# Three of four branch statistics moved, in pieces of eight batches, into the steps of the delta rule

**Profiler page.** The page is one execution under the profiler, slowest core; times in us unless marked ns, Lnnn a source line. Parts: engine busy times, 40 slices in busy tenths (PEclk is TensorE's granted clock), DMA queues, the critical chain, the costliest instruction groups (busy, mean ns, idle before and its releaser), DMA issues. The chain is left out here.

```text
span 1462.5 us, 28502 instructions
## 1 busy us (share of the span) xinstructions
PE 1165.1 (80%) x9292; PEld 693.0 (47%) x9292; DVE 1022.2 (70%) x1670; ACT 713.1 (49%) x2152; POOL 362.5 (25%) x404
## 2 busy tenths in 40 slices
PE   3996748477503994799999977888888779999998
PEld 2663413355402773455555542333333245666667
DVE  4443459244395588578787766999999847677776
ACT  1334436233422352588888866666666424223320
POOL 0332310671000000000000003888888900000000
PEclk9996559555555995699999998999999989999999
DMA  3000269322110010000000013000000000000000
GB/s 97 0 0 13 34 230 299 102 55 54 50 39 6 2 40 19 1 0 0 0 0 0 0 69 105 1 1 0 0 0 0 0 1 1 8 8 7 7 7 22
DMA packets 66778, 46.73 MB, mean 32 GB/s; under 512 B 38177, under 2 KB 61857, under 8 KB 66209
## 3 DMA queue, kind: packets, MB, share of 16 engines
q1 hardware_dynamic: 61490, 40.35, 9.5%
q10 hardware_dynamic: 5088, 3.55, 0.7%
q0 software_dynamic: 144, 2.10, 0.3%
HBM read 35.49 MB, written 6.29 MB: 29 GB/s over the span
## 5 line engine op out<-in xcount | busy, mean ns | idle before, releaser
L1333 ACT ACTIVATE exp_scores<-p_score,neg_score_max 128x128 f32<-128x128 f32 x512 | 182.7, 387 | 10.2 <-DVE neg_score_max L1386 10.2
L1570 PE MATMUL p_slots_in<-logits,x_slots_in 128*128 128x512 f32 x256 | 133.9, 614 | 30.1 <-ACT x_slots_in L1635 22.5
L1839 ACT ACTIVATE exp_t<-p_comb 128x512 f32<-128x512 f32 x128 | 76.5, 597 | 166.3 <-PE p_comb L1798 166.3
L1807 PEld LDWEIGHTS p_y<-slots_out,exp_t 128*128 128x128 f32 x1024 | 130.8, 192 | 38.3 <-issue 30.9
L1562 PE MATMUL p_logit<-phi_t,x_slots_in_t 128*128 128x512 f32 x256 | 135.4, 618 | 1.1 <-ACT x_slots_in_t L1606 0.5
L1796 PE MATMUL p_comb<-x_t,phi_t 128*128 (+1 forms) x256 | 131.1, 594 | 1.9 <-POOL slot_sel L1786 1.9
L1807 PE MATMUL p_y<-slots_out,exp_t 128*128 128x128 f32 x1024 | 131.2, 275 | 0.0
L1521 POOL TENSOR_TENSOR logits<-logits,slot_max 128x2048 f32<-128x2048 f32 x32 | 116.6, 3642 | 53.6 <-DVE neg_expert_max L1659 30.4
L1659 DVE TENSOR_REDUCE neg_expert_max<-logits 128x32 f32<-128x2048 f32 x32 | 119.2, 3725 | 0.0
L1531 POOL TENSOR_TENSOR logits<-logits,dispatch_sums 128x2048 f32<-128x2048 f32 x32 | 116.6, 3646 | 0.0
L1333 ACT ACTIVATION_READ_ACCUMULATOR exp_scores<-p_score,neg_score_max 128x1 f32 x512 | 115.8, 226 | 0.0
(11 more groups left out here) (250 smaller groups left out, 2230.5 us busy)
## 6 DMA issues: line engine op xcount, KB each, us to landing
toeplitz<-in_fir_taps SPq DMA_DIRECT2D x16, 1024.0 KB, 10.4
kt_qt_b<-qkv SPq DMA_DIRECT2D x32, 128.0 KB, 2.0
expert_w<-in_expert_w SPq DMA_DIRECT2D x1, 4096.0 KB, 14.2
x_res<-in_x SPq DMA_DIRECT2D x4, 512.0 KB, 11.3
scratch_blocks<-diag_blocks SPq DMA_DIRECT2D x32, 64.0 KB, 1.8
low<-scratch_blocks SPq DMA_DIRECT2D x1, 2048.0 KB, 7.9
scratch_inv<-inv POOLq DMA_DIRECT2D x1, 2048.0 KB, 6.7
inv_blocks<-scratch_inv SPq DMA_DIRECT2D x128, 16.0 KB, 1.7
```

The source lines that it names most:

```text
L1333: ins = act.activation(e[:, u, h, :], p_s[k][:, j * S:(j + 1) * S], ACT.Exp, bias=nmx[:, u, h:h + 1], accum_out=sm[:, u, h:h + 1])
L1570: mm = pe.matmul(p_x[q][:, :], xs[:, (v - USE) % 2, :], lg[:, (v - USE) % NL, 512 * q:512 * q + 512], start=False, stop=True, skip_group_c ...
L1807: mm = pe.matmul(p_y[u][:, j * D:(j + 1) * D], ec[:, u, k, j * S:(j + 1) * S], g.yt[:, k, :], start=k == 0 and j == 0, stop=k == ET - 1, s ...
```

**Starting point.**

- time, median of 3 runs: 1463.48 us (1462.03 to 1464.18)
- the profiled execution, own time: 1464.74 us
- span of the profiled execution: 1462.5 us
- PE busy: 1165.1 us, 80%
- DVE busy: 1022.2 us, 70%
- ACT busy: 713.1 us, 49%
- POOL busy: 362.5 us, 25%
- delta rule, 269 to 397 us: PE busy 96.19, DVE 48.44, ACT 46.44, POOL 50.14 us; PEclk 0.50
- branch statistics, 397 to 454 us: PE busy 0.00, DVE 55.38, ACT 15.45 us; PEclk 0.50
- first 106 us of the gate, 454 to 560 us: PE busy 89.44, DVE 68.02, ACT 45.15 us; PEclk 0.87
- transfer of the mask: 4 pieces of 512.0 KB, 6.1 us from issue to landing (median)

**Computes.**

```python
delta_out, _S = _delta_rule_chunkwise(tp(q), tp(k), tp(v_direct), jnp.transpose(beta, (0, 2, 1)))
delta_out = tp(delta_out)
local_short = _fir(v_direct, firs)
local_long = _fir(v_direct, firl)

def _stats(x):
    mean = jnp.mean(x, -1, keepdims=True)
    var = jnp.var(x, -1, keepdims=True)
    am = jnp.mean(jnp.abs(x), -1, keepdims=True)
    l2 = jnp.linalg.norm(x, axis=-1, keepdims=True)
    return jnp.concatenate([mean, var, am, l2], -1)

stats = jnp.concatenate([_stats(t) for t in (local_short, local_long, delta_out, v_direct)], -1)
hs_exp = jnp.broadcast_to(hs[:, :, None, :], (b, l, NH, hs.shape[-1]))
gin = jnp.concatenate([hs_exp, stats], -1)
logits = jax.nn.gelu(gin @ gW1 + gb1, approximate=False) @ gW2 + gb2
```

**Modification.**

`delta_rule` gets twelve units of work, one for each group of eight batches of the short, long and value branches. Unit w belongs to steps 3w to 3w + 2: ScalarE squares the piece (128 x 1024) in step 3w behind its other work of that step, and VectorE does the sum, the sum of magnitudes and the sum of squares in steps 3w, 3w + 1 and 3w + 2, one reduction in each, behind the masked grams. ScalarE's and VectorE's steps are all written out now, 36 of them; the loops of the other engines stay. `branch_statistics` keeps the delta branch alone, and the tail over all four. The transfer of the mask is still started there. The statistics' tiles are allocated ahead of `delta_rule`.

```diff
--- before.py
+++ after.py
@@ -562,6 +562,8 @@
 def delta_rule(nc, io, g):
     R = NCH
     LAST = B + NCH - 2
+    GB = 8
+    UNITS = 3 * B // GB
 
     def there(b):
         return not isinstance(b, int) or 0 <= b < B
@@ -590,6 +592,17 @@
         r_mm, z_done, y_mm, y_done, zeros, vzeros = (
             m.sem(n) for n in ("r_mm", "z_done", "y_mm", "y_done", "zeros", "v_zeros"))
         rest_zero = m.sem("rest_zero")
+        squares = m.sb("branch_squares_a", [128, 2, GB, D])
+        sq_done, sq_used = m.sem("early_sq_done"), m.sem("early_sq_used")
+        kinds = g.stats[:, :, :, :].rearrange("p b h (a k) -> p (b h) a k", k=4)
+
+        def unit(w):
+
+            n, source = divmod(w, 3)
+            r = slice(GB * n, GB * n + GB)
+            a = (0, 1, 3)[source]
+            x = (g.short[:, r, :], g.long[:, r, :], g.qkv[:, r, 2 * D:3 * D])[source]
+            return a, slice(GB * NH * n, GB * NH * n + GB * NH), x
         inv_in = [m.sem(f"inv_in{v}") for v in range(R)]
         skew = g.skew
 
@@ -717,10 +730,16 @@
                         for n in range(NCH):
                             act.activation(y[rows(n), (v - n) % R, :, :],
                                            p_y[rows(n), 0:D].rearrange("p (h d) -> p h d", h=NH), ACT.Copy).then_inc(y_done, 1)
+                    w = s // 3
+                    if s % 3 == 0 and w < UNITS:
+                        if w >= 2:
+                            act.wait_ge(sq_used, w - 1)
+                        act.activation(squares[:, w % 2, :, :], unit(w)[2], ACT.Square).then_inc(sq_done, 1)
 
                 act.sem_inc(taken, 1)
                 act.wait_ge(zeros, 2)
-                steps(act, step)
+                for s in range(B + R):
+                    step(s, s % R, s // R)
 
             @block.vector
             def _(dve):
@@ -739,20 +758,33 @@
                         after(dve, out_done, s - R + 1)
                         dve.tensor_tensor(ntp[:, v, :, :], p_g[:, :, 0:2 * S],
                                           bc(g.trimask.unsqueeze(1), [128, NH, 2 * S]), ALU.mult).then_inc(ntp_done, 1)
-
-                steps(dve, step)
+                    w, kind = divmod(s, 3)
+                    if w < UNITS:
+                        a, n, x = unit(w)
+                        by_batch = lambda t: t.rearrange("p (b h) -> p b h", h=NH)
+                        if kind == 0:
+                            dve.tensor_reduce(by_batch(g.s1[:, a, n]), x.rearrange("p b (h d) -> p b h d", d=DH), AX.X, ALU.add)
+                        elif kind == 1:
+                            dve.tensor_reduce(by_batch(kinds[:, n, a, 2]), x.rearrange("p b (h d) -> p b h d", d=DH), AX.X,
+                                              ALU.add, apply_absolute_value=True)
+                        else:
+                            dve.wait_ge(sq_done, w + 1)
+                            dve.tensor_reduce(by_batch(g.s2[:, a, n]),
+                                              squares[:, w % 2, :, :].rearrange("p b (h d) -> p b h d", d=DH),
+                                              AX.X, ALU.add).then_inc(sq_used, 1)
+
+                for s in range(B + R):
+                    step(s, s % R, s // R)
 
 
 
 def branch_statistics(nc, io, g):
     N = B * NH
     with Memory(nc) as m:
-        sq = [g.qkv[:, :, 0:D], m.sb("branch_squares", [128, B, D])]
-        s1, s2 = m.sb("branch_sum", [128, 4, N]), m.sb("branch_sumsq", [128, 4, N])
-        sq_done, sq_used, dve6, sum_done, l2_done = (
-            m.sem("br_sq_done"), m.sem("br_sq_used"), m.sem("dve6"), m.sem("br_sum_done"), m.sem("l2_done"))
-        branches = [g.short, g.long, g.delta, g.qkv[:, :, 2 * D:3 * D]]
-        heads = [x[:, :, :].rearrange("p b (h d) -> p b h d", d=DH) for x in branches]
+        sq = m.sb("branch_squares", [128, B, D])
+        s1, s2 = g.s1, g.s2
+        sq_done, dve6, sum_done, l2_done = m.sem("br_sq_done"), m.sem("dve6"), m.sem("br_sum_done"), m.sem("l2_done")
+        heads = g.delta[:, :, :].rearrange("p b (h d) -> p b h d", d=DH)
         kinds = g.stats[:, :, :, :].rearrange("p b h (a k) -> p (b h) a k", k=4)
         with nc.Block() as block:
             @block.sync
@@ -765,12 +797,7 @@
 
             @block.scalar
             def _(act):
-                for a in range(4):
-
-                    if a >= 2:
-                        act.wait_ge(sq_used, a - 1)
-                    act.activation(sq[a % 2][:, :, :], branches[a][:, :, :],
-                                   ACT.Square).then_inc(sq_done, 1)
+                act.activation(sq[:, :, :], g.delta[:, :, :], ACT.Square).then_inc(sq_done, 1)
 
                 act.wait_ge(sum_done, 1)
                 act.activation(kinds[:, :, :, 3].rearrange("p n a -> p a n"), s2[:, :, :], ACT.Sqrt).then_inc(l2_done, 1)
@@ -778,14 +805,13 @@
             @block.vector
             def _(dve):
                 step = Steps(dve, dve6)
-                for a in range(4):
-                    step.mark(dve.tensor_reduce(s1[:, a, :].rearrange("p (b h) -> p b h", h=NH), heads[a], AX.X, ALU.add))
-                    step.mark(dve.tensor_reduce(kinds[:, :, a, 2].rearrange("p (b h) -> p b h", h=NH), heads[a], AX.X,
-                                                ALU.add, apply_absolute_value=True))
-                    dve.wait_ge(sq_done, a + 1)
-                    dve.tensor_reduce(s2[:, a, :].rearrange("p (b h) -> p b h", h=NH), sq[a % 2][:, :, :].rearrange("p b (h d) -> p b h d", d=DH),
-                                      AX.X, ALU.add).then_inc(sq_used, 1)
-                dve.wait_ge(sq_used, 4)
+                a = 2
+                step.mark(dve.tensor_reduce(s1[:, a, :].rearrange("p (b h) -> p b h", h=NH), heads, AX.X, ALU.add))
+                step.mark(dve.tensor_reduce(kinds[:, :, a, 2].rearrange("p (b h) -> p b h", h=NH), heads, AX.X,
+                                            ALU.add, apply_absolute_value=True))
+                dve.wait_ge(sq_done, 1)
+                step.mark(dve.tensor_reduce(s2[:, a, :].rearrange("p (b h) -> p b h", h=NH),
+                                            sq[:, :, :].rearrange("p b (h d) -> p b h d", d=DH), AX.X, ALU.add))
                 step.wait()
                 dve.sem_inc(sum_done, 1)
                 mean = kinds[:, :, :, 0].rearrange("p n a -> p a n")
@@ -1930,8 +1956,9 @@
             inverses_and_filters(nc, io, g)
             g.skew = m1.sb("delta", [128, B + NCH, D])
             g.delta = g.skew[:, 0:B, :]
+            g.stats = m1.sb("branch_stats", [128, B, NH, 16])
+            g.s1, g.s2 = m1.sb("branch_sum", [128, 4, B * NH]), m1.sb("branch_sumsq", [128, 4, B * NH])
             delta_rule(nc, io, g)
-            g.stats = m1.sb("branch_stats", [128, B, NH, 16])
             g.mask = g.qkv[:, :, D:2 * D].bitcast(I32)
             g.mbias, g.valid = m1.sb("mask_bias", [128, B, S], BF16), m1.sb("any_key", [128, B])
             g.xw = [m1.sb(n, [128, D]) for n in ("xwq", "xwk", "xwv", "xwo")]
```

**Effect.** The edit saved 2.5% of the run time.

The kernel with the change takes 1425.22 us (median of 4, 1424.81 to 1427.72) against 1463.83 us (median of 4, 1462.03 to 1464.61): the ratio is 0.9746, with a 95% interval of 0.9734 to 0.9758. The forecast was 1424.0 us, 1420 to 1429.

What follows compares the result with a forecast made beforehand. VectorE alone was taken to bound the statistics stage, behind a barrier, and a ring of waits the delta rule: 1463.5 - 39.0 - 1.2 = 1423.3 us, with a little kept back 1424.0 us, range 1420 to 1429.

Steps and rivals of the forecast that it cites:

- term of the wrong sign: Delta rule: written-out steps start the masked grams 0.20 us after z, against 0.25 looped; 24 looped steps could give 1.2 us.
- the nine that leave: Statistics stage: nine of twelve back-to-back VectorE reductions, 4.33 us each, leave the span, 9 x 4.33 = 39.0 us.
- The moved work is free: Delta rule: a 1.1 us reduction fits VectorE's 2.19 us idle, a 0.9 us square ScalarE's 1.73; the ring should not lengthen.
- The way in which it could have failed: Delta rule: reductions slowed to 3.3 us make z 1.1 us late in 35 steps, 1464 to 1467 us; slower: chance 0.02.
- The mask's transfer stayed hidden: Statistics stage: the mask's transfer lands well inside the shorter stage, which still lasts about 18 us.
- The 0.7 us held back: Delta rule steps: a little kept back for ScalarE or code loading coming late, taking 1423.3 to 1424.0 us.

**Why the prediction was right, with one term of the wrong sign.**

**The stage had one bound, and it was the sum.** The prediction took the statistics stage as twelve reductions in a row on VectorE behind a barrier, with the gate's first matmul waiting for all, and priced the nine that leave at 9 x 4.33 = 39.0 us. The stage shrank from 56.64 to 17.71 us, by 38.93. This is the main cause of the 38.6 us that the medians show. It is in proportion too: with three of the nine moved and six put back the kernel took 1451.53 us, 26.3 more than with all nine moved, and its stage was 26.0 us longer, for 6 x 4.33 = 26.0. The Trainium skill, "VectorE: DVE Perf Modes", in the section on the TRN2 errata, gives a VectorE operation out of SBUF 58 cycles and one cycle an element at 0.96 GHz; an estimate by it is 4.33 us for 4096 elements and 1.13 us for 1024. The traces agree with both, read as the distance between neighbours (4.33 and 1.13 us), while the single records are longer (4.41 and 1.21 us), as the same section says of a single operation.

**The moved work is free because the ring waits elsewhere.** The prediction said that a reduction of about 1.1 us fits into 2.19 us of VectorE's idle time ahead of z, and a square of 0.9 us into 1.73 us of ScalarE's. The reduction was recorded at 1.21 us and left 0.96 us idle; the square was 1.06 us and left 0.72 to 0.75. VectorE's busy time in the delta rule rose by 41.2 us, and with the moved work left out the stretch from the first z to the mask's issue was no shorter (128.4 us, against 128.2 with it). A ring without z in it sets the step: the masked grams, then TensorE's matmuls for the next grams, `p_rest` and the outputs, and the masked grams again (334.26, 335.63, 336.80 and 337.23, 338.00 us in the kernel after). Even with a second reduction in every step, which took VectorE's idle time to zero, the kernel took 1426.83 us, 1.6 more by the medians, for 36 x 1.13 = 41 us of work, and the middle steps stayed at 3.74 to 3.75 us.

**The way in which it could have failed did not come.** It was that reductions would run three times as long beside GpSimd. They took 1.21 us up to 334 us, with GpSimd at work beside them, and 1.21 us in the rest, and GpSimd's own products took 393 ns against 394 before. The Trainium skill, "SBUF — State Buffer", in "Who interferes with whom", says that on this chip a `tensor_reduce` never contends with GpSimd for the port pair; the trace agrees.

**The written-out steps cost 1.0 to 1.3 us, where the prediction had them give 1.2.** This is the step that failed, by its sign. It was argued that masked grams start 0.20 us behind z in a written-out step against 0.25 us in the loop. The 0.20 us came from steps 0 to 3, which have no outputs to wait for. The last steps of the same trace, written out already and with outputs, had 0.43 us and were 3.74 us long, and they were the ones to read:

```profile
373.55 0.29 DVE L734 TENSOR_TENSOR z_rest<-delta,p_rest 128x128 f32<-128x128 f32 x1 [2.09 <-PE p_rest L669]
373.97 1.23 DVE L740 TENSOR_TENSOR masked_grams<-p_grams,const 128x1024 f32<-128x1024 f32 x1
377.28 0.29 DVE L734 TENSOR_TENSOR z_rest<-delta,p_rest 128x128 f32<-128x128 f32 x1 [2.09 <-PE p_rest L669]
```

With the steps written out and nothing moved, the same 0.43 and 3.74 us appeared, with ScalarE's loop kept or not. The distance to z was the wrong measure as well: 0.11 of the 0.18 us between 0.25 and 0.43 are a z that starts earlier (0.09 in place of 0.20 us after the signal of `p_rest`), and z is not in the ring (ScalarE's results that hang on it were ready 0.68 us before TensorE came to them). The other 0.07 us are the cause. The masked grams wait for two signals. In three looped steps of four a register instruction carries the early wait and the masked grams carry the late one, for the outputs, and start 0.02 us after that signal. In a written-out step an instruction that only waits (0.02 us long) stands ahead of the masked grams and carries the late wait, and they start 0.09 us after the signal. That is 0.07 us more in each of 18 looped steps that the change wrote out, 1.3 us. With the early wait dropped (z's wait had covered it already), the masked grams carried the late one, the written-out step was 3.67 us long and the stretch from the first z to the mask's issue 1.6 us shorter. The kernel then took 1423.43 us, 1.8 less by the medians, though the 95% intervals of the two ratios overlap. The Trainium skill, "Runtime: NRT & Kernel Launch", in "Instruction fetch mechanics", says that a taken branch whose target lies outside the pages at hand forces a fetch, and names this as one reason why kernels prefer full unrolling where possible. Here no such cost shows: a step took 3.67 us written out and 3.67 to 3.69 us in the loop, where the masked grams carried the late wait.

**The mask's transfer stayed hidden.** Its four pieces land 6.1 us after their issue, and the shorter stage lasts 17.7 us. The clock granted to TensorE was 0.50 in the delta rule and the statistics and 0.95 behind them, before and after alike.

The total came within 1.2 us of the forecast of 1424.0 us, and some of that is luck. The term of the wrong sign is worth up to 2.5 us. The 0.7 us held back for ScalarE or code loading coming late covered part of it. And the stretch behind the statistics, whose code is unchanged, was 1.9 us shorter in the profiled execution, which is the size by which executions differ there.

Open: whether putting the late wait last, with both kept, would give back the 0.07 us a step as dropping the early one did; why the time from the last z to the mask's issue differs between 4.1 and 4.7 us in kernels whose code there is the same; why the masked grams of a single step start late in some executions (0.24 us after the signal once in the kernel before, 0.46 us once with the moved work left out); and where the 1.3 us lie between the medians with the moved work and without it, if they are more than scatter.

**What to carry to other kernels.**

A stage in which one engine works alone behind a barrier is worth the sum of what it holds (here 38.93 us for 39.0); a neighbouring stage in which that engine waits for a ring of others can take the work for nothing, if it is cut into pieces shorter than the idle time in one turn of the ring and its inputs are ready. Read the idle time from the step that will carry the piece, and the price of a form (written out or looped) from a step of the same trace that already has that form and all of its waits. Where a short step repeats many times, drop a wait that another wait already covers, and look whether the wait that ends last stands on the working instruction or on one of its own ahead of it.

**What the runs showed of the hardware.**

- No VectorE instruction of the delta rule carried two waits: one of the two stood on a separate instruction ahead of the masked grams. Where that one carried the wait that ended last, the masked grams started 0.09 us after the signal, and where they carried it themselves, 0.02 us after. The step was 3.74 against 3.67 us long.
- An engine whose idle time is filled to the last (0.35 + 1.14 + 1.13 + 1.13 = 3.75 us in a step of 3.74) still did not slow the ring, since the late z shortened the wait for the outputs behind it.
- Neighbouring VectorE reductions overlap in the records by 0.08 us: 1.21 us long, 1.13 us apart; 4.41 long, 4.33 apart.
